# Four graph layers on one core: the third graph convolution run range by range into the edge layer, the edge layer's closing node batch norm interleaved, attention's small operands moved to PSUM

### What is the reference?

```python
# block 0, three graph convolutions between two dense layers
h = relu(h @ W_in.T + b_in)
for l in range(3):
    h = h + relu(gcn_conv(h, gcn_W[l], gcn_b[l]))     # sum over edges, weighted by degree
x = x + h @ W_out.T + b_out
h = maximum(layernorm(x), 0)
# block 1, the edge layer; _mlp is a batch norm of relu(h @ W + b)
node_feat = _mlp(h, W_node, ...)
edge_feat = _mlp(edge_attr, W_edge, ...)
message = _mlp(concatenate([h[src], h[dst], edge_feat], axis=1), W_msg, ...)
x = x + segment_sum(message, dst) + node_feat
# block 2: attention over the edges of each node (softmax, tanh)
# block 3: mean over neighbours, dense layers, batch norm
```

### What does the change do?

It has three parts. First, in the third convolution, each range's output product, layer norm and destination product are carried along two and three ranges behind the sums, instead of after all of them; the scatter of a range's four blocks waits for that range alone. For it the statistics of the edge features move into the first two convolutions (a group every 12 steps of the sums, where it was 16), and the constants from them and the row indices are made before the third. Second, behind the chunks the column sums of the node part start before the products of the tails, its squares go to ScalarE, and the sums per block stand between the groups of the batch norm. Third, the small tiles of attention (`top`, and the attended rows that were in `OX`) lie in PSUM.

```diff
-STAT_AT = {l * 7 * B + 8 + 16 * i: 9 * l + i for l in range(3) for i in range(9)}
+STAT_AT = {8 + 12 * i: i for i in range(len(STAT_GROUPS))}
...
 # GpSimd
-                if b % G == 0:
-                    pool.wait_ge(prod_used, EDGE_PRODUCTS + b // G + 1)
+                if b % 4 == 0:
+                    pool.wait_ge(prod_used, PRODUCT_NO[f"dst{b // 4}"])
                 pool.indirect_dma_start(out=F_dram, ...
...
 # VectorE
+            def to_x(k):
+                bl, nb, ps = product_of("out", k)
+                dve.tensor_tensor(X[:, bl, :], ps, X[:, bl, :], ALU.add).then_inc(prod_used, 1)
...
+                link(dve.tensor_reduce(lnm[:, bl], X[:, bl, :], AX.X, ALU.add))
+                link(dve.tensor_scalar(lnm[:, bl], lnm[:, bl], -1.0 / D, None, ALU.mult))
+                dve.tensor_tensor(H[:, bl, :], X[:, bl, :], over_blocks(lnm[:, bl], nb), ALU.add).then_inc(means_off, 1)
+            def normed(k):
...
+                dve.wait_ge(off_squares, k + 1)
+                link(dve.tensor_reduce(lnv[:, bl], TMP[k], AX.X, ALU.add))
...
+                rsqrt(lnv[:, bl])
...
+                dve.scalar_tensor_tensor(H[:, bl, :], H[:, bl, :], 0.0, over_blocks(lnv[:, bl], nb), ALU.max, ALU.mult).then_inc(h_ready, 1)
+            def edge_part(name, k, out):
+                bl, nb, ps = product_of(name, k)
+                dve.tensor_copy(out[:, bl, :], ps).then_inc(prod_used, 1)
...
+            for t in range(1, len(PB)):
+                if t >= 2:
+                    to_x(t - 2)
+                if t >= 3:
+                    edge_part("dst", t - 3, H)
+                last_conv(t - 1)
...
+                if t >= 2:
+                    normed(t - 2)
+            last_conv(6)
+            to_x(5)
+            edge_part("dst", 4, H)
...
 # TensorE, in the sums of the third convolution
+                            if k >= 2 and b == 3:
+                                out_product(k - 2)
+                            if k >= 3 and b == 6:
+                                dst_product(k - 3)
                         if k and b == 12:
                             product(k - 1)
...
+                            if k and b == 22:
+                                turned_in(k - 1)
+                            if k >= 2 and b == 23:
+                                turned_normed(k - 2)
...
 # VectorE, behind the chunks
+            dve.tensor_reduce(bn_rows[:, 0, :], NF.rearrange("p b c -> p c b"), AX.X, ALU.add).then_inc(y_ready, 1)
+            tails(0)
+            tails(1)
...
+            dve.tensor_tensor(NF, NF, over_nodes(nf_mean), ALU.subtract).then_inc(nf_part, 1)
...
+            for g in range(NG):
...
+                link(dve.tensor_tensor(X[:, bl, :], X[:, bl, :], NF[:, bl, :], ALU.add))
+                if g < NG - 2:
+                    block_sums_of(g + 1)
+            dve.engine_nop().then_inc(node_part_done, 1)
+            block_sums_of(NG - 1)
 # ScalarE
+            act.activation(NF_SQ, NF, ACT.Square).then_inc(nf_part, 1)
...
 # VectorE, attention
-                top = cmax[:, bl]
+                top, logit = tops[:, 0:nc_], cmax[:, bl]
...
-                link(dve.scalar_tensor_tensor(top, top, ends[:, 1:2], a_dst[:, bl], ALU.subtract, ALU.add))
-                link(dve.scalar_tensor_tensor(top, top, NEG_SLOPE, top, ALU.mult, ALU.max))
+                link(dve.scalar_tensor_tensor(logit, top, ends[:, 1:2], a_dst[:, bl], ALU.subtract, ALU.add))
+                link(dve.scalar_tensor_tensor(top, logit, NEG_SLOPE, logit, ALU.mult, ALU.max))
...
-                dve.tensor_tensor(OX[:, 0:nc_, :], OX[:, 0:nc_, :], over_nodes(ROWS[:, 2:3, :], nc_), ALU.add).then_inc(ox_ready, 1)
+                dve.tensor_tensor(ox, ox, over_nodes(ROWS[:, 2:3, :], nc_), ALU.add).then_inc(ox_ready, 1)
...
-                link(dve.tensor_tensor(X[:, bl, :], X[:, bl, :], OX[:, 0:nn // P, :], ALU.add))
+                dve.tensor_tensor(X[:, bl, :], attended[:, 0:nn // P, :], X[:, bl, :], ALU.add).then_inc(x_added, 1)
```

More of the change, by code:

```diff
@@ L262, in build_program @@
         psLow = [PS[:, 512 * k:512 * k + 512] for k in (4, 5)]
+        PTA = [PS[:, 512 * k:512 * k + 512].rearrange("p (k c) -> p k c", c=128) for k in (4, 5)]
+        ps_const = PS[0:D + 1, 3072:3072 + D]
         slots = [PS[0:P, 512 * k:512 * k + B * W] for k in range(BANKS)]
@@ L266, in build_program @@
         EXPS = [PS[0:P, 512 * k:512 * k + 512] for k in range(2, 5)]
-        side = PS[0:P, 2560:3072]
+        side, tops = PS[0:P, 2560:3060], PS[0:P, 3064:3068]
         lin_row, abs_row = PS[0:P, 3072:3584], PS[0:P, 3584:4096]
@@ L560, in _ @@
             pool.memset(TB[D:D + 1, :], 1.0).then_inc(tb_ones, 1)
[L562 to L565, removed]
             pool.wait_ge(last_idx, 1)
@@ L841, in _, with edge_constants, scaled_edge_weights, row_indices @@
             dve.wait_ge(ld_p, 16 * 4)
+            s_ = lambda k: ecols[:, k:k + 1]
+            def edge_constants():
+                dve.wait_ge(stat_sums, len(STAT_GROUPS))
+                dve.wait_ge(ld_e, 96)
+                link(dve.tensor_reduce(ecols[:, 3:5], esum[:, :, :], AX.X, ALU.add))
+                link(dve.tensor_scalar(ecols[:, 3:5], ecols[:, 3:5], 1.0 / E, None, ALU.mult))
+                link(dve.tensor_tensor(s_(5), s_(3), s_(2), ALU.add))
+                link(dve.tensor_tensor(s_(5), s_(5), s_(5), ALU.mult))
+                link(dve.tensor_tensor(s_(4), s_(4), s_(5), ALU.subtract))
+                dve.tensor_scalar(s_(4), s_(4), 0.0, BN_EPS, ALU.max, ALU.add).then_inc(var_ready, 1)
+                rsqrt(s_(4))
+                link(dve.tensor_tensor(s_(4), s_(4), s_(0), ALU.mult))
+                link(dve.tensor_tensor(s_(5), s_(3), s_(4), ALU.mult))
+                link(dve.memset(tcol, 0.0))
+                dve.tensor_tensor(tcol[:, D:D + 1], s_(1), s_(5), ALU.subtract).then_inc(edge_const, 1)
+            def scaled_edge_weights():
+                dve.wait_ge(edge_const_psum, 1)
+                dve.wait_ge(ld_w, 144)
+                link(dve.tensor_scalar(W3[:, 0:D], W3[:, 0:D], s_(4), None, ALU.mult))
+                link(dve.tensor_tensor(WT[D:D + 1, 7, :], WT[D:D + 1, 7, :], ps_const[D:D + 1, :], ALU.add))
+            def row_indices():
+                link(dve.tensor_scalar(lnm[:, :], deg[:, :], 0.5, 1.0e6, ALU.is_lt, ALU.mult))
+                link(dve.tensor_tensor(lnm[:, :], lnm[:, :], upto_pos[:, 1, :], ALU.add))
+                link(dve.tensor_copy(row_of[:, 0, :], lnm[:, :]))
+                link(dve.tensor_scalar(lnm[:, :], upto_pos[:, 0, :], 1.0, 0.0, ALU.subtract, ALU.max))
+                dve.tensor_copy(row_of[:, 1, :], lnm[:, :]).then_inc(last_idx, 1)
+                dve.wait_ge(last_idx, 1)
             for l in range(3):
@@ L874, in _ @@
[L874 to L882, removed]
+                if l < 2:
+                    summed_products(conv)
@@ L883, in to_x, with product_of, last_conv @@
+            def product_of(name, k):
+                bl, nb = blocks_of(k)
+                assert n_prod[0] + 1 == PRODUCT_NO[f"{name}{k}"]
+                dve.wait_ge(prod_psum, n_prod[0] + 1)
+                return bl, nb, POA[n_prod[0] % 2][0:P, 0:nb, 0:D]
+            def last_conv(k):
+                bl, nb, ps = product_of("conv", k)
+                conv(k, bl, nb, ps)
+                n_prod[0] += 1
+            def to_x(k):
+                bl, nb, ps = product_of("out", k)
                 dve.tensor_tensor(X[:, bl, :], ps, X[:, bl, :], ALU.add).then_inc(prod_used, 1)
-                dve.wait_ge(prod_used, n_prod[0] + 1)
+                n_prod[0] += 1
+                dve.wait_ge(prod_used, n_prod[0])
@@ L913, in batch_norm @@
[L913 to L929, removed]
@@ new lines, in _ @@
+            last_conv(6)
+            to_x(5)
+            edge_part("dst", 4, H)
+            link(dve.memset(SO_all[96:FULL], 0.0))
+            edge_part("src", 0, Y)
+            normed(5)
+            to_x(6)
+            dve.engine_nop().then_inc(layer_done, 1)
+            edge_part("src", 1, Y)
+            normed(6)
+            edge_part("dst", 5, H)
+            edge_part("src", 2, Y)
+            edge_part("dst", 6, H)
+            dve.wait_ge(prod_used, n_prod[0])
+            dve.engine_nop().then_inc(pq_ready, 1)
@@ L943, in _ @@
+            for k in range(3, len(PB)):
+                edge_part("src", k, Y)
+            dve.wait_ge(prod_used, n_prod[0])
             dve.engine_nop().then_inc(pq_ready, 1)
@@ L1055, in _, with tails, block_sums_of @@
                 dve.tensor_scalar(tail_hot[b], iota_f, lnv[:, b:b + 1], None, ALU.is_equal).then_inc(tails_hot, 1)
[L1057 to L1064, removed]
-                       use=lambda bl: link(dve.tensor_tensor(X[:, bl, :], X[:, bl, :], NF[:, bl, :], ALU.add)))
-            dve.engine_nop().then_inc(node_part_done, 1)
-            link(dve.tensor_scalar(sq_row, sq_row, 1.0 / E, None, ALU.mult))
-            for g in range(NG):
+            def tails(g):
```

(195 more changed lines are left out.)

97 lines of the change are left out of this document (37 added, 60 removed).

### What did one profiled run look like?

How to read it: one execution, slowest core, us unless ns; L and a number is a source line. 1 busy time by engine, 2 the same in 40 slices (tenths; PEclk the granted TensorE clock), 3 DMA queues, 4 the chain that set the end, 5 groups by cost and what they waited for, 6 DMA issues and landing times.

```text
span 1676.9 us, 23963 instructions
## 1 busy us (share of the span) xinstructions
PE 1260.6 (75%) x6177; PEld 765.7 (46%) x6177; DVE 1271.5 (76%) x3815; ACT 758.9 (45%) x1400; POOL 820.8 (49%) x659
## 2 busy tenths in 40 slices
PE   5666666698989865788888998888622677778594
PEld 4333333455555664455555655555422422222352
DVE  8989999714141363799898999898688999996735
ACT  1688788553535411233332333333101688889210
POOL 2332323000000058888888888888651478888001
PEclk9879888999999966899999999999556599999797
DMA  5011111373323044444444444444432000000001
GB/s 134 11 52 44 46 45 52 94 184 106 121 92 117 1 94 103 109 119 131 120 127 127 132 126 117 131 129 114 93 70 62 0 1 0 1 0 0 3 1 29
DMA packets 115026, 127.50 MB, mean 76 GB/s; under 512 B 59890, under 2 KB 106788, under 8 KB 114849
## 3 DMA queue, kind: packets, MB, share of 16 engines
q1 hardware_dynamic: 81605, 96.43, 20.8%
q0 software_dynamic: 33344, 30.15, 7.5%
HBM read 71.01 MB, written 55.02 MB: 75 GB/s over the span
## 4 chain that ended last, share of the span: by engine, by line
DVE 37%; PE 25%; POOL 15%; issue 10%; DMA 7%; ACT 5%; DVEq 0%; ACTq 0%; POOLq 0%; SPq 0%
POOL arena L590 14%; PE PS L1369 12%; DVE arena L716 7%; DMA arena<-src_part,counts_T 6%; DVE arena L715 5%; DVE PS L1152 5%; DVE arena L1173 4%; PE PS L1407 2%; PE PS L1347 2%; DVE arena L1013 2%; DVE arena L999 1%; PE PS L1413 1%; DMA arena<-dst_runs,row_of 1%; PE PS L1380 1%; PE PS L1335 1%
## 5 line engine op out<-in xcount | busy, mean ns | idle before, releaser
L590 POOL DMA_INDIRECT arena<-src_part,counts_T x345 | 437.3, 1268 | 105.3 <-issue 93.1
L619 POOL TENSOR_TENSOR arena<-arena 125x500 f32<-125x500 f32 (+1 forms) x175 | 196.1, 1151 | 92.0 <-ACT arena L1797 90.8
L1317 PE MATMUL PS<-arena 125*125 125x500 f16 x588 | 169.1, 448 | 94.0 <-DVE arena L716 73.7
L1369 PE MATMUL PS<-counts_T,arena 125*96 125x500 f16 (+1 forms) x1050 | 212.7, 359 | 6.9 <-DVE arena L820 6.9
L1525 PE MATMUL PS<-arena,counts_T 125*96 125x500 f16 x380 | 154.0, 405 | 77.9 <-DVE arena L989 77.5
L1596 PE MATMUL PS<-arena 125*97 125x500 f32 (+1 forms) x350 | 176.7, 607 | 41.9 <-DVE arena L1173 35.0
L716 DVE TENSOR_SCALAR arena<-arena 125x500 f16<-125x500 int16 x588 | 203.8, 347 | 0.0
L1767 ACT ACTIVATE arena<-arena 125x480 f32<-125x480 f32 x85 | 51.3, 604 | 334.6 <-DVE arena L1037 334.3
L551 POOL DMA_INDIRECT arena<-dst_runs,row_of x50 | 84.6, 1692 | 180.2 <-ACT arena L1661 179.1
L1317 PEld LDWEIGHTS PS<-arena 125*125 125x125 bf16 x588 | 92.9, 161 | 170.2 <-issue 145.7
L1369 PEld LDWEIGHTS PS<-counts_T,arena 125*96 125x96 f16 x1050 | 118.4, 125 | 89.2 <-issue 16.0
(11 more groups left out here) (349 smaller groups left out, 2447.4 us busy)
## 6 DMA issues: line engine op xcount, KB each, us to landing
dst_part_at_first_edge<-zeros SPq DMA_DIRECT2D x120, 170.0 KB, 2.1
arena<-dst_part_at_first_edge SPq DMA_DIRECT2D x85, 240.0 KB, 2.8
running_sums<-arena SPq DMA_DIRECT2D x85, 240.0 KB, 3.0
arena<-src_part,counts_T POOLq DMA_INDIRECT x345, 3.3
counts_T<-src_last_steps SPq DMA_DIRECT2D x21, 250.0 KB, 3.6
lent_counts<-counts_T SPq DMA_DIRECT2D x6, 732.4 KB
counts_T<-lent_counts SPq DMA_DIRECT2D x6, 732.4 KB
edge_attr_parts<-counts_T SPq DMA_DIRECT2D x6, 415.0 KB
```

The source lines that it names most:

```text
L590: pool.indirect_dma_start(out=Z[:, slot, k, :], out_offset=None, in_=P_dram, in_offset=bass.IndirectOffsetOnAxis(ap=src_idx[:, i * G + k:i ...
L619: pool.tensor_tensor(v, v, dst_rows[:, k % 2, 0, 0:nn], ALU.add).then_inc(att_added, 1)
L1317: pe.matmul(PS[0:P, bass.ds(regs[j], B * W)], onehotL[:, hot(s), :], onehotR[hot(s)], start=False, stop=True, skip_group_check=True).then_ ...
L1369: last = pe.matmul(PS[0:D, 512 * (k % 2):512 * (k % 2) + nn], SPL[:, s, b, :] if isinstance(b, int) else SPL[:, s, bass.ds(b, 1), :].rearr ...
```

### How fast was the old version?

| what | value |
|---|---|
| time, median of 3 runs | 1684.16 us |
| profiled execution, its time | 1678.81 us |
| profiled execution, its span | 1676.9 us |
| third convolution: TensorE busy in 490 to 568 us | 77.07 of 78 us, granted clock 0.98 |
| 568 to 603 us | TensorE 22.24, VectorE 20.59, ScalarE 13.07, GpSimd 6.70 of 35 us, clock 0.76 |
| 603 to 642 us | TensorE 27.45, VectorE 17.02, GpSimd 31.69 of 39 us, clock 0.59 |
| 642 to 1200 us, chunks of edges | GpSimd 441.38, VectorE 478.52 of 558 us |
| 1200 to 1290 us | VectorE 69.16, TensorE 30.98, GpSimd 44.45 of 90 us |
| 1330 to 1590 us, attention | VectorE 233.95, ScalarE 202.02, GpSimd 184.92, TensorE 192.55 of 260 us |

### What was expected?

Bounds: the engine chain and GpSimd's 25 scatters before the first gather, VectorE behind the chunks, VectorE in attention. Gains of 25 + 8 + 9 = 42 us give 1642 us, 1626 to 1660 in 8 cases of 10.

### What happened to the run time?

New time over old: 0.9754, so faster.

The changed kernel takes 1641.66 us (median of four runs, 1633.52 to 1644.75) against 1683.41 us: 0.9754 of the time before, 95% interval 0.9732 to 0.9775, or 41.8 us less. The forecast was 1642 us.

The account below looks back on a forecast made before the run.

Parts of the forecast that it names:

- The chain to the first gather, forecast 25 us: Third convolution's end to first gather: 45 us less, of which work put into the convolutions and waits leave about 25.
- The giving back: In the convolutions: 12 us for transposes and small products, less about 3 for moved statistics; 5 for short-range statistics; 3 for waits.
- the 45: From the end of the third convolution's sums to the first gather: 32 us, 45 us less than before.
- The forecast of 32 us for what stays: Before the first gather: the last two ranges' chain, some 18 us, then last scatters, source products and their store.
- Attention, forecast 9 us: VectorE's four-column operations drop from 1.05 to some 0.2 us, additions from 0.85 to 0.55, with an operand in PSUM.
- the discount from up to 14 us to 9: In attention, over seven ranges, up to 14 us of VectorE time saved, of which the prediction counted 9.
- Behind the chunks, forecast 8 us: After the chunks, only the last five of 25 node sums (10.81 us) stay at the end, some 8 us less.
- The other side: In-order TensorE stalls at interleaved transposes and closer statistics groups, 3 us at 18 places; gathers starve: 1692 us; slower 0.03.
- The 3 us that the forecast set aside for waits in the chained range: In the third convolution's chained range, waits cost another 3 us of the gain.

### Why was the prediction right in its time, and wrong in two of its terms?

The time came out as forecast, 1641.66 us for 1642, from three gains, as forecast. The kernel before with the chained convolution alone took 17.6 us less, and with attention's operands in PSUM alone 17.5 us less. The part behind the chunks was not run alone; of the 41.8 us it leaves 6.7 to it, a difference with several us of uncertainty, but the stage itself took 52.5 to 52.7 us in the three profiles without this part and 46.2 us in all four with it, 6.5 us less. The cause of the outcome is therefore no single one: GpSimd's scatters off the chain, a wait of VectorE removed from attention, and node sums no longer in a row at the end. That the forecast met the time to within 1 us is in part luck: it had the three gains at 25, 9 and 8 us, they measured 17.9, 13.8 and 6.5, and the errors cancel.

**The chain to the first gather, forecast 25 us, measured 17.9 us.** The prediction first took 45 us off the stretch from the third convolution to the first gather, and then gave 20 back for work put into the convolutions: 12 for transposes and products, 5 for two groups of edge statistics in the first convolution's short last range, 3 for waits. The giving back was right in sum: the last four-block product of the third convolution comes 19.1 us later, of which the third convolution itself makes 8.5 us and the first two 10.9, less 0.2 for an earlier start. One piece was looked at alone: in the short range TensorE waits 1.9 and 3.1 us for ScalarE's passes over the groups, and with these groups moved out the first convolution took 5.1 us less, though the second, which took one of them, grew by 1.4. The step that failed is the 45: the stretch fell from 76.6 to 39.6 us, 37 us. The forecast of 32 us for what stays counted the chain of the last two ranges well enough (18 us forecast, and the last destination product was copied 20.4 us after that product), but it left only 14 us for the last scatters, the source products and their store, and these took 19.2. The scatters are no part of it: the last one ends as the source product is complete. The stores and the index load did not end the chain before, because 37 us of scatters ran over them. Now the source product is complete at about 610.8 us, 5.5 us behind the destination product, and the gather starts at 624.5 us. In those 13.7 us SyncE issues the store of the source product in 8.3 us, behind a store of the destination product that took it 6.1 us, and then the index load. With the index load issued first the stretch was 38.3 us, in one run, and ended on the store's landing. That the store itself can be brought forward was not tried.

**Attention, forecast 9 us, measured 13.8 us.** The rows were read rightly: four-column operations of 1 us that wait instead of work. The operations that got shorter add up to the measured amount: the addition of `a_dst` falls from 6.3 to 1.3 us, the product ahead of it from 3.3 to 1.4, the bias addition by 5 (3.3 of them in a first one of 3.57 us), the addition to `x` from 5.2 to 2.8; the leaky slope, of which the rows before had 6.0 us, gave nothing. The failed step is the discount from up to 14 us to 9, for which the prediction gave no reason; it holds if other engines take part of the gain. With attention's part alone VectorE's wait for the exponentials stayed at 14.3 us for 14.5, its whole idle time at 23.3 us for 23.9, and the stage fell by 14.7 us: VectorE's time was the stage's time.

The mechanism shows in one operation that the change left slow. The leaky slope reads the logit twice from SBUF, and only its output is in PSUM. In the changed kernel's timeline (start us, us, engine, line, operation) it stands beside GpSimd's additions:

```profile
1377.83 3.71 POOL L622 TENSOR_TENSOR arena<-arena 125x500 f32<-125x500 f32 x3
...
1379.21 0.22 DVE L1210 SCALAR_TENSOR_TENSOR arena<-PS,arena,dinv 125x4 f32<-125x4 f32 x1
1379.47 0.90 DVE L1211 SCALAR_TENSOR_TENSOR PS<-arena 125x4 f32<-125x4 f32 x1
1380.40 0.16 DVE L1212 SCALAR_TENSOR_TENSOR arena<-dinv,PS 125x4 f32<-125x4 f32 x1
```

Three additions of 1.24 us follow one another from 1377.83, and the second ends at 1380.34. The leaky slope starts inside it and ends at 1380.37, just behind it, while its neighbours with one input in PSUM need 0.22 and 0.16 us. The changed kernel's other four long ones do the same: 0.89 to 0.92 us three times and 2.63 us once, where it sat through two more additions, and each ends 0.02 to 0.03 us behind an addition. Reading SBUF is not slow by itself: in the kernel before, where no addition was running as it started, the slope took 0.16 us from SBUF. With its input written once more to PSUM it fell from 1067 to 171 ns on average. The Trainium skill, "SBUF — State Buffer", section "SBUF: two separate sides", says that VectorE operations with two SBUF inputs and GpSimd operations that read SBUF hold one pair of ports exclusively, and that the later one waits for the whole instruction. The traces agree: 1067 ns beside a running addition, 171 ns with one input moved. The wait of 2.63 us goes beyond it: the slope waited from 1341.01 us through two additions that began after it, and not for one instruction alone. Two inputs are not the whole condition in this kernel: the product ahead of the addition of `a_dst`, with a single tensor input in SBUF, also took up to 0.92 us before the change and ended 0.03 us behind an addition where it was long; with input and output in PSUM it takes 0.23 us. No run separates what it waited for.

**Behind the chunks, forecast 8 us, measured 6.5 us.** The long row of node sums at the end went from 10.81 us to 2.41 us, which is the 8 forecast. Two things were not counted. The column sum, put in front, reads the node part before its load is there: VectorE stood idle for 4.0 us ahead of it, and it starts only 4.0 us earlier in the stage than before. And the sums taken off the end did not vanish: VectorE's share of four of the five groups, 1.23 us each, now stands ahead of that end, one before the sum of the squares and three between the groups of the batch norm, a cost that the forecast put at nothing. With it and the copies of the tails, and although the squares went to ScalarE, VectorE takes 34.1 us from the start of the column sum to the last addition to `x`, for 27.9 before. Whether GpSimd's 25 row gathers, which end at 1223.4 us, shortly before the last sums start at 1226 us, would have held the end anyway was not tested.

**The other side.** The forecast gave a 3% chance to a slower kernel, by TensorE stalling at the interleaved work and the gathers starving at their start. It priced the stalls at 3 us in 18 places, which is 54 us, and the total at 1692 us, where 1642 and 54 make 1696. From 515 us to 586 us, in which the last four-block product of the changed kernel falls, TensorE shows no wait at all, so in the third convolution the interleaved work cost its own time and nothing more. The stage of the chunks took 552.6 to 557.9 us with the chained convolution and 552.7 to 553.5 without, so the gathers lost a few us at most. The 3 us that the forecast set aside for waits in the chained range were not needed there; the first two convolutions cost 10.9 us, for the 5 forecast and some 3 more for the statistics moved into them.

### What carries over to other kernels?

When a long step is taken out of a chain, look at what ran under its cover: here two stores and an index load became the new end, and the stretch fell by 37 us and not by the 45 expected. Very short operations with mean times of a microsecond were waits here, and on the engine that sets its stage's time all of that wait could be counted; for VectorE beside GpSimd, look at which inputs come from SBUF. Work spread at even steps can fall into a step that is itself short: with the statistics groups kept out of the short range the first convolution took 5.1 us less, and both convolutions that hold them 3.7 us less. Sums moved from the end of a chain into its middle still cost their time on the engine that the chain runs on.

### What did the runs show of the hardware that was not expected?

Putting only the output of a VectorE operation in PSUM did not end its wait for GpSimd: the leaky slope took 998 ns on average with its output in SBUF and 1067 ns with it in PSUM, each long one ending just behind an addition, and only an input moved to PSUM brought it to 171 ns. A VectorE operation can sit through several additions: one slope took 2.63 us, one bias addition 3.57 us, beside additions of some 1.25 us. A store of 1.2 MB in rows of 96 floats, issued by SyncE right behind another of that size, took 8.3 us to issue in the changed kernel, where the same store standing apart from the other took 6.0 us before; with the index load first it took 9.0 us and landed 11.9 us after its first issue. The chunk stage, the same code in every kernel, took 552.6 to 557.9 us from profile to profile.
